# Four buffers for the scaled quantised product, and the last batch added on VectorE

## What was changed

`y_q` gets four buffers instead of two and moves to another place in SBUF, where earlier stages kept data that is no longer needed. The loops over batches that scale and that issue the accumulating transfers are unrolled. SyncE stores the residual early for the first seven batches only. For the last batch VectorE adds `y_q` to the residual in SBUF, two tiles at a time, and SyncE stores each half with a plain transfer.

```diff
-    y_q = [here(f"y_q{n}", [P, TB, C], F32) for n in range(2)]
+    here = region(stage_at, arena_at + 16 * 1024)
+    y_q = [here(f"y_q{n}", [P, TB, C], F32) for n in range(4)]
...
-        repeat(sp, B, store_out)
-        sp.wait_ge(sem("out_stored"), 16 * B)
-        for odd in range(2):
-            sp.wait_ge(sem(f"out_added{odd}"), 16 * (B // 2))
+        repeat(sp, B - 1, store_out)
+        for half in range(2):
+            tiles = slice((B - 1) * TB + 2 * half, (B - 1) * TB + 2 * half + 2)
+            sp.wait_ge(sem("x_final"), half + 1)
+            sp.dma_start(chunks(out)[:, tiles, :], x_sb[:, tiles, :]).then_inc(sem("last_stored"), 16)
+        sp.wait_ge(sem("out_stored"), 16 * (B - 1))
+        sp.wait_ge(sem("last_stored"), 16 * 2)
+        for n in range(4):
+            sp.wait_ge(sem(f"out_added{n}"), 16 * len(range(n, B - 1, 4)))
...
-        def add_out(i, odd):
-
+        pool.wait_ge(sem("out_stored"), 16 * (B - 1))
+        for i in range(B - 1):
             apart(pool, ("down_scaled", i + 1))
-            pool.dma_start(chunks(out)[:, ds(i * TB, TB), :], y_q[odd][:, :, :], accum_op=ALU.add).then_inc(sem(f"out_added{odd}"), 16)
-        pool.wait_ge(sem("out_stored"), 16 * B)
-        pairs(pool, B, add_out)
+            pool.dma_start(chunks(out)[:, i * TB:(i + 1) * TB, :], y_q[i % 4][:, :, :], accum_op=ALU.add).then_inc(sem(f"out_added{i % 4}"), 16)
...
-        def finish(i, odd, more=True):
+        def finish(i, more=True):
             if more:
-                round_hidden(i + 2, odd)
-            at_least(dve, "down_done", i + 1)
-            at_least(dve, f"out_added{odd}", 8 * (i - odd))
-            dve.tensor_tensor(out=y_q[odd][:, :, :], in0=ps[:, 4 + 2 * odd:6 + 2 * odd, :].rearrange("p b (j c) -> p (b j) c", j=2),
+                round_hidden(i + 2, i % 2)
+            dve.wait_ge(sem("down_done"), i + 1)
+            at_least(dve, f"out_added{i % 4}", 16 * (i // 4))
+            dve.tensor_tensor(out=y_q[i % 4][:, :, :], in0=ps[:, 4 + 2 * (i % 2):6 + 2 * (i % 2), :].rearrange("p b (j c) -> p (b j) c", j=2),
                               in1=down_row[:, :].unsqueeze(1).to_broadcast([P, TB, C]), op=ALU.mult).then_inc(sem("down_scaled"), 1)
...
-        pairs(dve, B - 2, finish)
-        finish(B - 2, 0, more=False)
-        finish(B - 1, 1, more=False)
+        for i in range(B):
+            finish(i, more=(i + 2 < B))
+        dve.wait_ge(sem("down_scaled"), B)
+        for half in range(2):
+            tiles = slice((B - 1) * TB + 2 * half, (B - 1) * TB + 2 * half + 2)
+            dve.tensor_tensor(out=x_sb[:, tiles, :], in0=x_sb[:, tiles, :], in1=y_q[(B - 1) % 4][:, 2 * half:2 * half + 2, :],
+                              op=ALU.add).then_inc(sem("x_final"), 1)
```

## What the kernel has to compute

```python
def _L1_ffn_ref(x, clip_x, clip_down, w_gate, w_up, w_down):
    xq = _act_fake_quant(x, clip_x[0])
    gate = jnp.einsum('bsh,ih->bsi', xq, _weight_fake_quant(w_gate))
    up = jnp.einsum('bsh,ih->bsi', xq, _weight_fake_quant(w_up))
    h = _act_fake_quant(jax.nn.silu(gate) * up, clip_down[0])
    return jnp.einsum('bsi,hi->bsh', h, _weight_fake_quant(w_down))
...
x = x + _L1_ffn_ref(_layernorm(x, axis=-1), ...)
```

## The kernel as it stood

| | before |
|---|---|
| time, median of 3 runs | 1124.24 us (1116.9 to 1128.01) |
| the profiled execution, its time | 1122.71 us |
| the profiled execution, its span in the trace | 1121.1 us |
| mean granted clock of TensorE, share of full speed | 0.913 |
| TensorE matmuls busy | 975.0 us (87%) |
| VectorE busy | 538.8 us (48%) |
| ScalarE busy | 388.5 us (35%) |
| GpSimd busy | 432.6 us (39%) |

### Profiler output for the unedited kernel

One profiled execution on the slowest core, in us unless ns is written; L12 is line 12 of the kernel. 1 busy time (PEld: TensorE's weight loads), 2 busy tenths in 40 slices (PEclk: granted clock), 3 DMA queues, 4 the chain that ended last, 5 costly groups with the idle time before them and its releaser, 6 DMA issues.

```text
span 1121.1 us, 17581 instructions
## 1 busy us (share of the span) xinstructions
PE 975.0 (87%) x5316; PEld 783.1 (70%) x5321; DVE 538.8 (48%) x1033; ACT 388.5 (35%) x648; POOL 432.6 (39%) x252
## 2 busy tenths in 40 slices
PE   4388999699999997999999999999999599957563
PEld 3146776478888886888888888888888577722242
DVE  0865774264663342333333333333245348659995
ACT  1121332233232322333223333323223146567593
POOL 2801110037740005481488772962077042125212
PEclk9687998599999998999999999999999856679978
DMA  7920000113420001212134322230032011110038
GB/s 250 344 60 1 39 37 39 75 38 118 146 94 19 0 19 51 104 63 101 49 120 140 129 75 100 69 137 28 19 94 62 1 39 56 38 38 1 0 39 111
DMA packets 49839, 82.41 MB, mean 74 GB/s; under 512 B 5520, under 2 KB 37776, under 8 KB 49808
## 3 DMA queue, kind: packets, MB, share of 16 engines
q0 software_dynamic: 15456, 44.05, 13.1%
q1 hardware_dynamic: 34352, 37.97, 10.3%
HBM read 53.95 MB, written 27.00 MB: 72 GB/s over the span
## 4 chain that ended last, share of the span: by engine, by line
PE 73%; DVE 10%; issue 6%; ACT 4%; DMA 3%; SPq 2%; DVEq 0%; POOL 0%; POOLq 0%; ACTq 0%
PE ps L827 19%; PE ps L788 15%; PE ps L614 10%; PE ps L854 10%; PE ps L799 6%; PE ps L739 4%; PE ps L835 3%; PE ps L711 2%; DMA out_dram<-y_q 2%; DMA raw_down<-in_L_ffn_w_down_dram 1%; PE ps L734 1%; DVE s_lo L1397 1%; PE ps L703 1%; PE ps L842 1%; DVE raw_gate L1225 1%
## 5 line engine op out<-in xcount | busy, mean ns | idle before, releaser
L454 POOL TENSOR_TENSOR ring<-stage,ones_f 128x2048 fp32r<-128x2048 f32 x30 | 109.4, 3646 | 234.9 <-DVEq L127 112.8
L827 PE MATMUL ps<-ring,x_hi 128*128 x624 | 177.6, 406 | 2.3 <-DVE x_lo L1421 2.3
L788 PE MATMUL ps<-sx_hi,ring 128*128 128x512 f32 x512 | 170.4, 398 | 8.3 <-DVE sx_lo L1385 6.1
L456 POOL TENSOR_TENSOR ring<-stage,ring 128x2048 fp32r<-128x2048 f32 x30 | 139.2, 4641 | 2.4
L1411 DVE TENSOR_TENSOR hid<-ps,gelu 128x512 f32<-128x512 f32 x78 | 54.0, 692 | 161.4 <-ACT gelu L1062 161.4
L827 PEld LDWEIGHTS ps<-ring,x_hi 128*128 128x128 f32 x624 | 112.6, 190 | 23.2 <-issue 2.9
L788 PEld LDWEIGHTS ps<-sx_hi,ring 128*128 128x128 f32 x512 | 96.9, 189 | 30.4 <-issue 6.2
L854 PE MATMUL ps<-ring,hT_hi 128*128 x624 | 116.7, 287 | 1.2 <-DVE hT_lo L1415 1.2
L470 POOL TENSOR_TENSOR rstd<-var_eps,neg_half 128x4 f32<-128x4 f32 x32 | 33.5, 1047 | 213.1 <-DVE var_eps L1176 203.9
L1062 ACT ACTIVATE gelu<-ps 128x512 f32<-128x512 f32 x78 | 46.6, 597 | 172.4 <-PE ps L827 172.4
L788 PE MATMUL ps<-sx_lo,ring 128*128 128x512 f32 x256 | 101.7, 397 | 0.0
(11 more groups left out here) (241 smaller groups left out, 1653.6 us busy)
## 6 DMA issues: line engine op xcount, KB each, us to landing
stage<-in_L_ffn_W_dram POOLq DMA_DIRECT2D x24, 1024.0 KB, 6.1
rows_dram<-zeros SPq DMA_DIRECT2D x1, 4992.0 KB, 16.2
xb<-rows_dram SPq DMA_DIRECT2D x39, 128.0 KB, 2.0
y_dram<-y_sb SPq DMA_DIRECT2D x39, 128.0 KB, 1.7
x_sb<-in_x_dram SPq DMA_DIRECT2D x1, 4096.0 KB, 27.6
rowsT_dram<-xn2T SPq DMA_DIRECT2D x8, 512.0 KB, 2.6
sx<-rowsT_dram SPq DMA_DIRECT2D x8, 512.0 KB, 3.2
out_dram<-x_sb SPq DMA_DIRECT2D x8, 512.0 KB, 2.9
```

What stands on the lines that cost most here:

```text
L454: pool.tensor_tensor(out=hi, in0=stage[:, n, :], in1=ones_f[:, 0:1].to_broadcast([P, PIECE]), op=ALU.mult).then_inc(sem("hi_split"), 1)
L456: pool.tensor_tensor(out=lo, in0=stage[:, n, :], in1=hi.bitcast(F32), op=ALU.subtract).then_inc(sem("piece_split"), 1)
L788: ins = pe.matmul(ps[:, 2 * q + m % 2, :], shared_piece(buf, q, part, k, m * P, P), xs[:, k, :], start=(k == 0 and part == 0 and xs is sx_ ...
L827: ins = pe.matmul(ps[:, 2 * half + u, :], xs[:, k, :], ring_flat[:, ds(w + at, HALF)], start=(k == 0 and xs is x_hi and part == 0), stop=( ...
```

## On the chip

Faster: a run takes 0.84% less time than it did.

| | before | changed |
|---|---|---|
| time, median of 20 runs each | 1124.63 us (1115.47 to 1135.03) | 1117.86 us (1110.45 to 1128.94) |
| mean of the same 20 runs | 1124.8 us | 1119.0 us |
| ratio, changed to before | | 0.9916, 95% interval 0.9887 to 0.9945 |
| the profiled execution, its time | 1122.71 us | 1118.91 us |
| its span | 1121.1 us | 1117.0 us |

The kernel became faster by 0.8% by the ratio, 6.8 us by the medians and 5.8 us by the means. The ratio leaves out executions that are more than 1.5% above the fastest of the same kernel, five of the changed kernel's 20 and one of the 20 of before, and that is part of why it shows more than the medians or the means do: without these six the means alone give 0.9927.

What follows compares the result with a forecast made beforehand. The last stage was bound by batch 7's scaling waiting for a buffer, then its transfer's 6.2 us landing; without these the end moves from 1120.3 to 1115.5, 5 us less, so 1119 us from the 1124.24 us median, range 1113 to 1125.

Steps and rivals of the forecast that it cites:

- The wait for a buffer: Last stage: batch 6's scaling starts at about 1105.2 instead of 1107.50, batch 7's at about 1108.4 instead of 1112.19.
- The adds on VectorE: Last batch: two 128x512 adds, each between half of a 1.24 us scaling and 1.04 us, done at 1110.9 to 1111.7.
- The plain stores: End of last stage: a plain 512 KB store lands in 2.9 us, so the halves land at about 1113.8 to 1114.6.
- the rival that the forecast named: Last stage: plain stores queue behind two accumulating transfers on the same engines and slow them, ending near 1120; no separate chance.
- The price of an accumulating transfer: Last stage: each fills the 16 DMA engines for 4.1 us, so batch 6's, issued at about 1107.7, ends nearer 1116.
- The sum: End of last stage: put at 1115.5 against 1120.3 before, 5 us less.
- The stages ahead and the unrolling: Everything ahead of 1105 stays as it is; unrolling the two loops gives DVE nothing, as its work fills the period.
- The slow outcome that the forecast named: Stores queued to near 1120 plus a few fetches for unrolled code: 1127 us in all; over 1% slower had chance 0.03.

Runs made afterwards that it cites:

- the second timing: The changed kernel timed once more, 12 executions, beside the unchanged kernel before: ratio 0.9967 (0.9928 to 1.0006), mean 1120.1 us against 1123.8 us.

## Review

### Why the prediction was right

**What was forecast.** 1119 us, within 1113 to 1125, and no change over 1%: the last 57 us of the kernel would be 4.8 us shorter and nothing ahead of them would move. The 4.8 us were sound and the mechanism held, but two terms behind them were wrong in opposite directions, so part of the closeness is luck. The changed kernel took 1117.86 us in the median (1124.63 us before), and its last stage 52.0 us against 57.0 us in one pair of profiles and 52.0 against 57.1 us in another.

**The main cause.** The kernel ends when the DMA engines have finished what is left for them after the last scaling, and the change leaves them less, and earlier. Before, the last scaling waited 3.47 us for its buffer, and behind it stood a full accumulating transfer of 512 KB that took 6.2 us to land. With the last batch added on VectorE and stored plainly, and only two buffers, the last scaling still waited 3.80 us for its buffer, but the stores landed in 2.3 us, and the stage took 52.7 us instead of 57.0 us. With four buffers alone, and an accumulating transfer at the end as before, it took 53.7 us, since that transfer started earlier but queued. With both it took 52.0 us. So the two halves do largely the same thing: each by itself gives most of the 5.0 us (4.3 us and 3.3 us, in each 0.4 us from the unrolled loops, which stand in both), and each adds little to the other (the buffers 0.7 us, the add on VectorE 1.7 us). In the whole change the last scaling starts 44.0 us into the stage instead of 48.1 us, but its stores then wait for the accumulating transfer of batch 6, so 8.1 us are left behind its start; with two buffers it was only 5.4 us.

**The wait for a buffer.** Forecast: batch 6's scaling directly behind batch 5's, and batch 7's released by TensorE at 1108.4 us instead of by a transfer at 1112.19 us. It came so: the two scalings stand back to back, and the last one starts at 1108.92 us in an execution whose stage began 0.8 us later, so 0.3 us earlier than forecast. The unrolled loops, forecast as worth nothing, account for 0.2 us of that.

**The adds on VectorE.** Forecast between 0.62 and 1.04 us for each half; measured 0.68 to 0.69 us.

**The plain stores.** This term was mis-sized. The forecast let the halves land in at most 2.9 us and named the sharing of the engines only as a reason to end at 1115.5 us. They took 5.0 us, since the accumulating transfer of batch 6 was under way: their first packet started 3.4 us after the issue, when that transfer had almost run out. With that transfer left out the first packet started after 0.9 us, the halves landed in 2.3 us and the stage took 49.3 us. So waiting for the shared engines gives back 2.7 us of what the earlier scaling won. That is the rival that the forecast named, plain stores held up by two accumulating transfers; it came, but it cost about 2.7 us, and the end did not move out to 1120 us.

**The price of an accumulating transfer.** This term was mis-sized as well, the other way. The forecast took the busy share of the engines, 52.8% of 62 us for eight transfers, as 4.1 us of full engines each, and had batch 6 land near 1116 us. Its landing 7.7 us behind an issue at 1107.54 us is 50.2 us into the stage, where the forecast means 51.9 us. Back to back such transfers land 2.7 to 2.8 us apart (seen with four buffers alone, at about 195 GB/s). GpSimd also issued it 1.1 us behind the one before, where the forecast had 1.8 us. The busy share overstates the price for two reasons that the traces show. Packets overlap on an engine: from 1111 to 1114 us of the changed kernel, while only packets of accumulating transfers move, their times add up to 123.5% of the 16 engines. And a packet took 0.10 us there, against 0.124 us in the mean over the last stage of the kernel before (52.8% of 62 us on 16 engines, over 4224 packets), where the transfers are spread out. The two factors, 1.235 and 1.22, take 4.1 us down to 2.7 us.

**The sum.** The two errors nearly cancel, and the number in between was set by judgement: 1115.5 us lies even before the 1116 us at which the forecast's own transfer of batch 6 lands. It is 51.4 us into the stage, and the last store landed at 51.6 us. Counted to the end of the span, with the 0.8 us that followed the last landing before, the forecast is 52.2 us and the measurement 52.0 us. The closeness of 1119 us to 1117.86 us says less, as single executions of the changed kernel went from 1110.45 to 1128.94 us.

**The stages ahead and the unrolling.** Forecast as worth nothing. This was off by 0.4 us: with the loops unrolled and nothing else changed, the stage took 56.6 us instead of 57.0 us. The slow outcome that the forecast named, with the unrolled code costing time as well, did not come. At equal granted clock the whole kernel is 3.3 to 3.9 us faster, and a little more as that clock counts the shortened stage too; the last stage gives 5.0 us, so there is no sign of a gain ahead of it. The ratio of 0.9916 (9.4 us) of the first timing overstates the change; the second timing gave 0.9967.

The Trainium skill, "DMA: Bandwidth & Descriptors", section "Anatomy of one DMA — SWDGE (gpsimd) path", gives about 2.0 us plus the bytes over 436 GB/s, which is an estimate of 3.2 us for 512 KB. The accumulating transfers here, which GpSimd issues, took 5.7 to 7.9 us to land. The measurement decides.

### What to carry to other kernels

Before giving a last stage more buffers, look at what the transfer engines have left to do when the last result is ready: buffers move issues forward, but transfers then queue, and with the last transfer made cheap the second pair of buffers was worth only 0.7 us. A transfer that adds in DRAM is a poor last step. The add on the vector engine took 1.3 us for the whole batch, and when the engines were free the kernel ended 5.4 us behind the start of the last scaling and not 8.9 us. Here the cheap last store still waited for the accumulating transfers issued before it: leaving out the transfer of batch 6 took another 2.7 us off. Where executions differ by 8 us for each 0.01 of clock, compare the lengths of the touched stage and the executions at equal clock, not medians of three, and remember that a shortened stage with a low clock changes the mean clock itself.

### What the runs showed of the hardware

- While accumulating transfers from SBUF to DRAM run, the full engines move about 195 GB/s; plain stores move 323 to 391 GB/s on engines just as full.
- A 256 KB store lands in 2.3 us when the engines come free within 1 us and in 5.0 us when issued behind two accumulating transfers still under way, though another engine issued it. Its packets did not mix with theirs: the first one started 3.4 us after the issue (3.2 us in a second profile), when the accumulating transfers had almost run out, and 0.9 us after it with one transfer fewer in front.
- While only packets of accumulating transfers move and the engines are full, their times add up to 123.5% of the 16 engines, so a transfer's share of busy time (3.85 to 4.1 us of all engines) is more than it holds up the next one (2.7 to 2.8 us).
- The kernel before took 1114.45 to 1139.44 us in different executions, along with its mean granted TensorE clock, which went from 0.894 to 0.926, while the last stage kept its length within 0.1 us (57.0 us at clock 0.913, 57.1 us at 0.903).
